# q/k/v weights ahead of adjacency in the DMA queue, matmuls without a purpose between the first steps, new lists of steps for all engines

## What was changed

1. In the DMA queue parts 1 and 2 of the q/k/v weights now follow part 0 at once; batch 0's adjacency and batch 1's rows come behind them.
2. 19 in place of 12 matmuls on the zeroed tile ahead of the list, and five more as steps of the list: three between the two first groups of transposes, two ahead of the first q/k products.
3. All lists but SyncE's are in a new order. The multisets of the other steps are the same.
4. A few waits are added that the new orders need (`x_hi`, `head_scored`, `n_hi`, `a_hi`, `v_products`, `fc2_products`).

```diff
-WARM_UP = 12
+WARM_UP = 19
 PE_ORDER = [
-    ('xT', 0, 0), ('xT', 0, 1), ('qk', 0, 0), ('qk', 0, 2), ('scores', 0, 0), ('scores', 0, 1),
-    ('qk', 0, 3), ('scores', 0, 2), ('scores', 0, 3), ('v', 0, 0), ('scores', 0, 4), ('scores', 0, 5),
-    ('turn', 0, 0), ('v', 0, 1), ('scores', 0, 6), ('scores', 0, 7), ('xT', 1, 0), ('turn', 0, 1),
+    ('xT', 0, 0), ('warm', 0, 0), ('warm', 0, 0), ('warm', 0, 0), ('xT', 0, 1), ('warm', 0, 0),
+    ('warm', 0, 0), ('qk', 0, 0), ('qk', 0, 2), ('scores', 0, 0), ('scores', 0, 1), ('qk', 0, 3),
+    ('scores', 0, 2), ('scores', 0, 3), ('v', 0, 0), ('turn', 0, 0), ('scores', 0, 4), ('v', 0, 1),
+    ('turn', 0, 1), ('scores', 0, 5), ('scores', 0, 6), ('turn', 0, 2), ('scores', 0, 7), ('xT', 1, 0),
...
 ACT_ORDER = [
-    ('x', 0, 0), ('wqkv', 0, 0), ('x', 0, 1), ('wqkv', 0, 1), ('wqkv', 0, 2), ('k', 0, 0),
-    ('q', 0, 0), ('q', 0, 1), ('q', 0, 2), ('wsq', 0, 0), ('k', 0, 1), ('q', 0, 3),
+    ('wqkv', 0, 0), ('wqkv', 0, 1), ('x', 0, 0), ('wqkv', 0, 2), ('x', 0, 1), ('k', 0, 0),
+    ('q', 0, 0), ('q', 0, 1), ('q', 0, 2), ('k', 0, 1), ('q', 0, 3), ('exp', 0, 0),
...
 DVE_ORDER = [
-    ('stats1', 0, 0), ('stats1', 0, 1), ('normx', 0, 0), ('normx', 0, 1), ('wqkv', 0, 0), ('x', 0, 0),
-    ('x', 0, 1), ('stats1', 1, 0), ('stats1', 1, 1), ('normx', 1, 0), ('wqkv', 0, 1), ('normx', 1, 1),
-    ('k', 0, 0), ('q', 0, 0), ('q', 0, 1), ('wqkv', 0, 2), ('mask', 0, 0), ('mask', 0, 1),
+    ('stats1', 0, 0), ('stats1', 0, 1), ('normx', 0, 0), ('wqkv', 0, 0), ('normx', 0, 1), ('x', 0, 0),
+    ('wqkv', 0, 1), ('x', 0, 1), ('wqkv', 0, 2), ('stats1', 1, 0), ('stats1', 1, 1), ('k', 0, 0),
+    ('q', 0, 0), ('q', 0, 1), ('q', 0, 2), ('mask', 0, 0), ('mask', 0, 1), ('k', 0, 1),
...
 POOL_ORDER = [
-    ('roots1', 0, 0), ('roots1', 0, 1), ('masks', 0, 0), ('roots1', 1, 0), ('roots1', 1, 1), ('wsq', 0, 0),
-    ('masks', 1, 0), ('divide', 0, 0), ('divide', 0, 2), ('divide', 0, 3), ('divide', 0, 4), ('divide', 0, 5),
-    ('fc1', 0, 0), ('divide', 0, 6), ('divide', 0, 7), ('divide', 0, 8), ('fc1', 0, 1), ('divide', 0, 9),
+    ('roots1', 0, 0), ('roots1', 0, 1), ('roots1', 1, 0), ('roots1', 1, 1), ('masks', 0, 0), ('divide', 0, 0),
+    ('divide', 0, 2), ('fc1', 0, 0), ('divide', 0, 3), ('divide', 0, 4), ('divide', 0, 5), ('fc1', 0, 1),
+    ('divide', 0, 6), ('fc1', 0, 2), ('divide', 0, 7), ('divide', 0, 8), ('divide', 0, 9), ('masks', 1, 0),
...
             load_x(0)
             load_wqkv(0)
+            load_wqkv(1)
+            load_wqkv(2)
             sp.dma_start(adj_words[:, 0], adj_d[0]).then_inc(adj_in[0], 16)
             load_x(1)
-            load_wqkv(1)
-            load_wqkv(2)
...
             def v_products(b, u):
                 ps = take_bank("v", b, u)
+                pe.wait_ge(xT_lo_done, at(2, b, u))
...
             def x_hi(b, u):
+                if b > 0:
+
+                    act.wait_ge(qk_ready, at(QK, b - 1, QK - 1) - 2)
+                    act.wait_ge(v_ready, at(2, b - 1, u))
                 act.wait_ge(xT_ready, at(2, b, u))
...
+            def head_scored(b, h):
+
+                if b > 0:
+                    act.wait_ge(scores_ready, at(TILES, b - 1, QT * h + QT - 1))
```

More of the change, by code:

```diff
@@ L46 @@
 PE_ORDER = [
-    ('xT', 0, 0), ('xT', 0, 1), ('qk', 0, 0), ('qk', 0, 2), ('scores', 0, 0), ('scores', 0, 1),
-    ('qk', 0, 3), ('scores', 0, 2), ('scores', 0, 3), ('v', 0, 0), ('scores', 0, 4), ('scores', 0, 5),
-    ('turn', 0, 0), ('v', 0, 1), ('scores', 0, 6), ('scores', 0, 7), ('xT', 1, 0), ('turn', 0, 1),
-    ('turn', 0, 2), ('scores', 0, 8), ('scores', 0, 9), ('turn', 0, 3), ('xT', 1, 1), ('turn', 0, 4),
-    ('scores', 0, 10), ('scores', 0, 11), ('shift', 0, 0), ('turn', 0, 5), ('scores', 0, 12), ('values', 0, 0),
@@ L52 @@
[L52 to L61, removed]
@@ L62 @@
-    ('turn', 1, 12), ('values', 1, 2), ('turn', 1, 13), ('fc1', 0, 0), ('fc1', 0, 1), ('turn', 1, 14),
[5 rows of a table removed]
-    ('attn', 1, 0), ('attn', 1, 1), ('next', 0, 0), ('nextb', 0, 0), ('next', 0, 1), ('next', 0, 2),
-    ('nextb', 0, 1), ('nextb', 0, 2), ('fc1', 1, 0), ('next', 0, 3), ('fc1', 1, 1), ('nextb', 0, 3),
[4 rows of a table removed]
-    ('next', 1, 2), ('nextb', 1, 0), ('nextb', 1, 1), ('nextb', 1, 2), ('next', 1, 3), ('nextb', 1, 3),
+    ('xT', 0, 0), ('warm', 0, 0), ('warm', 0, 0), ('warm', 0, 0), ('xT', 0, 1), ('warm', 0, 0),
@@ new lines @@
+    ('warm', 0, 0), ('qk', 0, 0), ('qk', 0, 2), ('scores', 0, 0), ('scores', 0, 1), ('qk', 0, 3),
+    ('scores', 0, 2), ('scores', 0, 3), ('v', 0, 0), ('turn', 0, 0), ('scores', 0, 4), ('v', 0, 1),
+    ('turn', 0, 1), ('scores', 0, 5), ('scores', 0, 6), ('turn', 0, 2), ('scores', 0, 7), ('xT', 1, 0),
+    ('scores', 0, 8), ('turn', 0, 3), ('scores', 0, 9), ('xT', 1, 1), ('turn', 0, 4), ('scores', 0, 10),
+    ('turn', 0, 5), ('scores', 0, 11), ('values', 0, 0), ('scores', 0, 12), ('turn', 0, 6), ('qk', 1, 0),
@@ new lines @@
+    ('scores', 0, 13), ('scores', 0, 14), ('turn', 0, 7), ('turn', 0, 8), ('qk', 1, 1), ('scores', 0, 15),
+    ('qk', 1, 2), ('turn', 0, 9), ('values', 0, 1), ('scores', 1, 0), ('turn', 0, 10), ('turn', 0, 11),
+    ('scores', 1, 1), ('qk', 1, 3), ('scores', 1, 2), ('turn', 0, 12), ('turn', 0, 13), ('scores', 1, 3),
+    ('scores', 1, 4), ('values', 0, 2), ('scores', 1, 5), ('turn', 0, 14), ('turn', 0, 15), ('scores', 1, 6),
+    ('scores', 1, 7), ('v', 1, 0), ('turn', 1, 0), ('turn', 1, 1), ('scores', 1, 8), ('scores', 1, 9),
@@ new lines @@
+    ('values', 0, 3), ('scores', 1, 10), ('turn', 1, 2), ('turn', 1, 3), ('scores', 1, 11), ('v', 1, 1),
+    ('turn', 1, 4), ('turn', 1, 5), ('scores', 1, 12), ('wo', 0, 0), ('wo', 0, 1), ('turn', 1, 6),
+    ('turn', 1, 7), ('scores', 1, 13), ('values', 1, 0), ('scores', 1, 14), ('shift', 0, 0), ('turn', 1, 8),
+    ('turn', 1, 9), ('values', 1, 1), ('nT', 0, 0), ('nT', 0, 1), ('yT', 0, 0), ('scores', 1, 15),
+    ('turn', 1, 10), ('yT', 0, 1), ('attn', 0, 0), ('turn', 1, 11), ('attn', 0, 1), ('turn', 1, 12),
@@ L75 @@
+    ('turn', 1, 13), ('values', 1, 2), ('fc1', 0, 0), ('fc1', 0, 1), ('turn', 1, 14), ('turn', 1, 15),
[10 rows of a table added]
+    ('nextb', 0, 3), ('fc2b', 1, 6), ('fc2b', 1, 7), ('next', 1, 0), ('next', 1, 1), ('next', 1, 2),
+    ('nextb', 1, 0), ('nextb', 1, 1), ('nextb', 1, 2), ('next', 1, 3), ('nextb', 1, 3),
 ]
 ACT_ORDER = [
-    ('x', 0, 0), ('wqkv', 0, 0), ('x', 0, 1), ('wqkv', 0, 1), ('wqkv', 0, 2), ('k', 0, 0),
-    ('q', 0, 0), ('q', 0, 1), ('q', 0, 2), ('wsq', 0, 0), ('k', 0, 1), ('q', 0, 3),
-    ('exp', 0, 0), ('k', 0, 2), ('k', 0, 3), ('exp', 0, 1), ('exp', 0, 2), ('exp', 0, 3),
@@ new lines @@
+    ('q', 0, 0), ('q', 0, 1), ('q', 0, 2), ('k', 0, 1), ('q', 0, 3), ('exp', 0, 0),
+    ('exp', 0, 1), ('k', 0, 2), ('exp', 0, 2), ('wattn', 0, 0), ('k', 0, 3), ('split', 0, 0),
+    ('exp', 0, 3), ('exp', 0, 4), ('split', 0, 1), ('wsq', 0, 0), ('v', 0, 0), ('exp', 0, 5),
+    ('split', 0, 2), ('x', 1, 0), ('exp', 0, 6), ('split', 0, 3), ('exp', 0, 7), ('v', 0, 1),
+    ('split', 0, 4), ('exp', 0, 8), ('x', 1, 1), ('wsq', 0, 2), ('split', 0, 5), ('exp', 0, 9),
+    ('exp', 0, 10), ('second', 0, 0), ('split', 0, 6), ('exp', 0, 11), ('exp', 0, 12), ('q', 1, 0),
@@ new lines @@
+    ('split', 0, 7), ('exp', 0, 13), ('q', 1, 1), ('split', 0, 8), ('k', 1, 0), ('k', 1, 1),
+    ('split', 0, 9), ('q', 1, 2), ('q', 1, 3), ('exp', 0, 14), ('second', 0, 1), ('split', 0, 10),
+    ('exp', 0, 15), ('split', 0, 11), ('o', 0, 0), ('k', 1, 2), ('split', 0, 12), ('split', 0, 13),
+    ('exp', 1, 0), ('exp', 1, 1), ('exp', 1, 2), ('second', 0, 2), ('split', 0, 14), ('exp', 1, 3),
+    ('split', 0, 15), ('exp', 1, 4), ('k', 1, 3), ('exp', 1, 5), ('exp', 1, 6), ('split', 1, 0),
+    ('split', 1, 1), ('divide', 1, 3), ('second', 0, 3), ('split', 1, 2), ('split', 1, 3), ('o', 0, 1),
@@ new lines @@
+    ('exp', 1, 7), ('v', 1, 0), ('split', 1, 4), ('split', 1, 5), ('exp', 1, 8), ('exp', 1, 9),
+    ('v', 1, 1), ('divide', 1, 7), ('exp', 1, 10), ('exp', 1, 11), ('split', 1, 6), ('exp', 1, 12),
+    ('split', 1, 7), ('second', 1, 0), ('divide', 1, 9), ('divide', 1, 10), ('split', 1, 8), ('split', 1, 9),
+    ('n', 0, 0), ('n', 0, 1), ('exp', 1, 13), ('split', 1, 10), ('bnext', 0, 0), ('second', 1, 1),
+    ('yT', 0, 0), ('split', 1, 11), ('yT', 0, 1), ('exp', 1, 14), ('a', 0, 0), ('a', 0, 1),
@@ new lines @@
+    ('o', 1, 0), ('split', 1, 12), ('split', 1, 13), ('exp', 1, 15), ('hidden', 0, 0), ('split', 1, 14),
+    ('split', 1, 15), ('second', 1, 2), ('hidden', 0, 1), ('second', 1, 3), ('hidden', 0, 2), ('o', 1, 1),
+    ('hidden', 0, 3), ('hidden', 0, 4), ('hidden', 0, 5), ('hidden', 0, 6), ('hidden', 0, 7), ('n', 1, 0),
+    ('n', 1, 1), ('yT', 1, 0), ('yT', 1, 1), ('a', 1, 0), ('a', 1, 1), ('hidden', 1, 0),
+    ('y2', 0, 0), ('hidden', 1, 1), ('y2', 0, 1), ('hidden', 1, 2), ('hidden', 1, 3), ('z', 0, 0),
@@ L102 @@
+    ('hidden', 1, 4), ('hidden', 1, 5), ('hidden', 1, 6), ('z', 0, 1), ('hidden', 1, 7), ('z', 0, 2),
```

(68 more changed lines are left out.)

## The computation

```python
h = layernorm(x)
q, k, v = h @ Wq, h @ Wk, h @ Wv                       # 256x256 each, split in 4 heads
sim = where(adj, q @ k.T * 64**-0.5, -big)             # adj: 512x512 bool per batch
x = x + softmax(sim) @ v @ Wo + bo
n = layernorm(x)
a = (n * ln_g + ln_b) @ attn_w.T + attn_b + (n * ln_g + ln_b)
y = gelu(a @ fc1[e].T + fc1_b[e]) @ fc2[e].T + fc2_b[e]   # 256 -> 1024 -> 256, expert e
out = x + gelu(y @ next_w.T + next_b)
```

## The kernel as it stood

| | before |
|---|---|
| time, median of 3 runs | 153.89 us |
| span of the profiled execution, slowest core (core 3) | 152.0 us |
| spans of the 8 cores | 151.0 to 152.0 us |
| mean granted TensorE clock, die 0 / die 1 | 0.983 / 0.987 |
| busy, core 3: PE / DVE / ACT / POOL | 140.1 / 112.5 / 106.8 / 71.7 us |
| TensorE, longest waits on core 3 | 2.0 us (first transposes for the normalised rows), 1.5 us (first products for xT_lo), 0.8 us (a transpose for a divided tile) |
| DMA queue, first 20 us of core 3 | 3.29 MB |
| w_qkv parts, issue to landing | 8.3 us (median of 3, 256 KB each) |
| adjacency, issue to landing | 7.5 us (median of 2, 256 KB each) |

### One profiled run, no edit

The page is one execution under the profiler, slowest core; times in us unless marked ns, Lnnn a source line. Parts: engine busy times, 40 slices in busy tenths (PEclk is TensorE's granted clock), DMA queues, the critical chain, the costliest instruction groups (busy, mean ns, idle before and its releaser), DMA issues.

```text
span 152.0 us, 2368 instructions; the slowest of 8 cores (151.0 to 152.0 us)
## 1 busy us (share of the span) xinstructions
PE 140.1 (92%) x752; PEld 114.0 (75%) x752; DVE 112.5 (74%) x272; ACT 106.8 (70%) x210; POOL 71.7 (47%) x87
## 2 busy tenths in 40 slices
PE   6459899989999999998799999999989999999992
PEld 2139676688888589897588888889868888888891
DVE  5668899999999999999999928283774914621153
ACT  3044999999999999999598699893016558930441
POOL 2438192775999995585817386069640000000000
PEclk9956999999999999999999999999999999999998
DMA  4989144000000360000000000000000000110004
GB/s 113 245 203 254 49 146 137 0 2 0 0 0 0 58 226 0 0 0 0 4 0 0 0 4 0 2 0 0 2 4 0 0 0 35 37 37 0 0 4 169
DMA packets 6510, 6.58 MB, mean 43 GB/s; under 512 B 481, under 2 KB 6242, under 8 KB 6498
## 3 DMA queue, kind: packets, MB, share of 16 engines
q1 hardware_dynamic: 6498, 6.43, 15.2%
HBM read 5.38 MB, written 1.05 MB: 42 GB/s over the span
## 4 chain that ended last, share of the span: by engine, by line
PE 65%; DVE 16%; issue 9%; POOL 4%; ACT 3%; POOLq 1%; DMA 0%; DVEq 0%; ACTq 0%
PE work_ps L435 23%; PE pT_ps L554 8%; PE pT_ps L610 7%; PE o_ps L569 4%; PE o_ps L568 4%; DVE probs L899 4%; PE score_ps L542 4%; PE score_ps L543 3%; PE score_ps L610 3%; PE work_ps L627 2%; PE work_ps L452 2%; DVE pT_lo L811 2%; DVE wqkv_split L811 2%; POOL x_rows L1030 2%; DVE x_rows L938 2%
## 5 line engine op out<-in xcount | busy, mean ns | idle before, releaser
L1047 POOL TENSOR_TENSOR probs<-probs,inv_total 128x512 f32<-128x512 f32 x26 | 26.7, 1040 | 15.2 <-DVE inv_total L907 15.2
L811 DVE TENSOR_TENSOR wqkv_split<-hid,qk 128x512 fp32r<-128x512 f32 x16 | 11.9, 756 | 17.2 <-ACT qk L663 17.2
L700 ACT ACTIVATE probs<-probs,shift 128x512 f32<-128x512 f32 x32 | 23.1, 726 | 0.1
L811 DVE TENSOR_TENSOR pT_lo<-pT_ps,pT_hi 128x512 fp32r<-128x512 f32 x32 | 21.6, 684 | 0.7 <-ACT pT_hi L663 0.5
L899 DVE CUSTOM_DVE_ANT_0 probs<-score_ps,mask 128x512 f32<-128x512 f32 x32 | 21.5, 680 | 0.1
L554 PE MATMUL pT_ps<-ident,probs 128*128 128x128 f32 x128 | 19.1, 275 | 2.1 <-DVE pT_lo L811 1.2
L554 PEld LDWEIGHTS pT_ps<-ident,probs 128*128 128x128 f32 x128 | 14.9, 141 | 6.9 <-POOL probs L1047 1.9
L663 ACT ACTIVATE pT_hi<-pT_ps 128x512 fp32r<-128x512 f32 x32 | 18.8, 597 | 1.8 <-PE pT_ps L554 1.4
L764 ACT ACTIVATE hid<-work_ps,cols 128x512 f32<-128x512 f32 x16 | 11.0, 686 | 7.4 <-PE work_ps L435 7.3
L663 ACT ACTIVATE qk<-work_ps 64x512 fp32r<-64x512 f32 x24 | 14.3, 594 | 1.9 <-PE work_ps L435 1.4
L542 PE MATMUL score_ps<-qk 128*128 128x512 f32 x32 | 14.1, 442 | 1.0 <-DVE qk L811 0.6
(11 more groups left out here) (117 smaller groups left out, 354.9 us busy)
## 6 DMA issues: line engine op xcount, KB each, us to landing
...
```

The source lines that it names most:

```text
L700: A(probs[:, i, :], probs[:, i, :], ACT.Exp, bias=shift[:, i:i + 1], scale=-1.0, accum_out=total[:, i:i + 1]).then_inc(exp_done, 1)
L811: V.tensor_tensor(dst, src, f32(hi), ALU.subtract).then_inc(done, 1)
L1047: G.tensor_tensor(probs[:, i, :], probs[:, i, :], inv_total[:, i:i + 1].broadcast_to([P, TOKENS]), ALU.mult).then_inc(probs_done["pool"], 1)
```

## Timing with the edit

Change in run time: +1.7%.

| | before | after |
|---|---|---|
| time, median | 154.29 us (4 runs, 153.54 to 154.70) | 156.81 us (4 runs, 155.43 to 157.41) |
| ratio, 95% interval | | 1.0169 [1.0125, 1.0213] |
| span of the profiled execution, slowest core | 152.0 us (core 3) | 155.7 us (core 0) |
| spans of the other cores | 151.0 to 151.8 us | 152.1 to 154.8 us |
| busy on that core: PE / DVE / ACT / POOL | 140.1 / 112.5 / 106.8 / 71.7 us | 143.4 / 113.7 / 106.5 / 72.3 us |

What follows compares the result with a forecast made beforehand. It took VectorE and ScalarE work to bound 20 to 40 us, with TensorE having little idle time later. Clock 1.0, earlier scores 0.3 and v weights 0.7 us took 153.9 to 151.9 us, range 150.0 to 153.8.

Steps and rivals of the forecast that it cites:

- the rest of the new lists: All engines' remaining order: same work moved between full engines; could give back a microsecond or win one; no term in the sum.
- The gain that was forecast: Whole kernel: from 153.9 us down by 1.0, 0.3 and 0.7 us to 151.9 us.
- Matmuls through the prologue hold the clock: Prologue, TensorE: matmuls keep the higher clock level on every core, worth 1.0 us.
- The weights' high parts move into idle time: ScalarE's prologue copies, 1.35 us, fall into idle time; first score tile near 16 us, not 17.56; 0.3 us beyond the clock.
- The low part of the v weights: VectorE's 0.69 us at 18.26 us moves ahead of the scores, shortening the stretch bound by VectorE and ScalarE: 0.7 us.
- The sum: Forecast time: 153.9 - 1.0 - 0.3 - 0.7 = 151.9 us.
- The way to the other side: fc1 splits between first divisions, x behind weight copies, work banks stalling: head start lost, some 2 us added, 155.9 us.
- The range: Forecast time of the whole kernel between 150.0 and 153.8 us; slower by over 1% given 0.10.

## Afterwards

### Why the prediction was wrong

The step of the prediction that failed is the one that put the rest of the new lists at nothing. The main cause of the measured outcome, 1.7% slower, lies in these lists and is one step of GpSimd: the low part of the next layer's weights runs beside VectorE's second low part of batch 0's `a`. Each reads two operands from SBUF, the VectorE operation takes 1.77 us in place of 0.69 on all eight cores, and TensorE stands for 1.0 us ahead of the first fc1 product. With that step put one place later (and the second half of the rows normalised first, with no measurable gain by itself: 1.0165 against 1.0169), the ratio fell from 1.0165 to 1.0044 and the median core's span from 153.1 to 151.9 us. The gain that was forecast is missing because, of the 1.4 us by which the first mask came earlier on a core at full clock, 1.3 are given back by the ninth mask: VectorE and ScalarE are both full there.

Point by point:

- **Matmuls through the prologue hold the clock: 1.0 us.** The clock did rise, to 0.996 or more on six of eight cores where seven were below 0.99 before. The microsecond did not reach the end, and on two cores of the profiled execution TensorE still stood for 2.3 and 1.9 us and fell to the lower level. That a core at full clock ended 1.0 us earlier before the change did not mean that the same would hold after it: its lead was the earlier first mask alone (18.1 against 19.0 us on the slowest core, then 130.4 us on both), and VectorE now gives such a lead back.
- **The weights' high parts move into idle time, the first scores start near 16 us: 0.3 us.** The first mask did come 1.4 us earlier on the core at full clock (16.7 in place of 18.1 us). But VectorE is nearly full from 10 us on (6.28 of 6.7 us up to the first mask), and the eighth mask came at 27.5 in place of 27.6 us. With the old lists behind the new start, the first mask came as early, the eighth 11.2 to 13.1 us later in place of 9.6, and the kernel was 0.8% slower than before. So the head start is given back with the old lists too. That kernel also had batch 1's rows normalised behind the third mask, so a head start without this work behind it was not measured.
- **The low part of the v weights, 0.69 us, leaves the full stretch: 0.7 us.** It stood ahead of the first mask already (17.3 us on the core at full clock), so nothing left the stretch behind the masks by it. But the same list moves batch 1's normalising, 1.7 us, from 13.2 us to 20.3 us, into that stretch. The sum counted what was to leave and not what came in; the diff showed both. Nor is VectorE alone there: with the old start ahead of the new lists this work is out of the stretch, and the ninth mask comes 12.5 us after the first in place of 12.7 (11.4 before the change), as VectorE then waits for ScalarE. Putting the work ahead of the low parts of k, in the kernel with the GpSimd step moved, made it 1.4 points slower (1.0187 against 1.0044): batch 1's rows now come behind the weights, and the scores waited for them.
- **The rest of the new lists can give back a microsecond or win one**, and was put at zero in the sum. This is the step that failed by most: the new lists behind the old start measured 2.7% slower. From the eighth mask to the last addition it takes 122.2 us in place of 120.8 on the core at full clock, and 1.0 of those 1.4 us are the collision (121.15 us without it). Where the other 0.4 us go stays open.
- **The way to the other side** was named as GpSimd's fc1 splits between the divisions and stalls of the work banks, at 155.9 us. The time came near to that, 156.8 us, but by another mechanism: not a transpose that lacks a divided tile, but a VectorE operation held up by a GpSimd one.
- **The range** ended at 153.8 us. The time is that of the slowest of eight cores: over its runs the changed kernel's slowest core lies 2.0 us above its median core, before 0.9 us. The profiled execution shows two reasons. Where the weights land late, the first mask is late: 19.2 and 19.1 us on the two slow cores, 16.5 to 17.5 us on the other six. And near the last layernorm a GpSimd operation of 0.23 us takes 1.44 on the slowest core, which costs it another 0.9 us (123.1 in place of 122.2 us behind the eighth mask). Neither was cured. With the second half of the rows normalised first, a late core waited one step later, for `x` behind the weights in ScalarE's list (first mask at 19.4 us, clock 0.989); with `x` first, no core was that late, but most started later than without it, and the ratio stayed (1.0028 against 1.0044). The second collision was not tried.
